# Masking the turned probabilities: Scalar copies them out of PSUM, Vector and GpSimd mask one half each

### Which function is being tuned?

```python
def _L0_attn_ref(x, w_qkv, w_out):
    ...
    scores = jnp.einsum('bhnqd,bhnkd->bhnqk', qb, k_kv) * scale      # k_kv: the block before, and the own block
    scores = jnp.where(_band_mask(nb), scores, NEG_INF)              # (tj >= ti + 1) & (tj <= ti + WIN)
    attn = jax.nn.softmax(scores, axis=-1)
    ob = jnp.einsum('bhnqk,bhnkd->bhnqd', attn, v_kv)
    ...
    return out @ w_out

x = x + _L0_attn_ref(_L0_cond_ref(x, cond_1024, L0_cond_weight), L0_attn_w_qkv, L0_attn_w_out)
x = x + _L0_ffn_ref(_L0_cond2_ref(x, cond_1024, L0_cond2_Wx, L0_cond2_Wh, L0_cond2_b), ...)
```

### Which lines change?

Scalar copies the turned bank into a new SBUF tile `turned`, at the head of each slot. Vector multiplies the tile by `own_mask` and GpSimd by `prev_mask`, each with a semaphore of its own in place of the shared `masked`. PE's next turn waits for the copy, its product with the values for both masks, and Scalar's next copy for both masks of the unit before. GpSimd's list is put in order as well: in slot s the mask of unit s - 4, then the product with the inverse sums of unit s - 1.

```diff
+    turned, _ = put("turned", [P, GH, P], x_at)
...
-        masked = sem("masked")
+        turned_out = sem("turned_out")
+        own_masked = sem("own_masked")
+        prev_masked = sem("prev_masked")
...
@@ gpsimd
-            for U in range(UNITS):
+            def prev_of(U):
+
+                gp.wait_ge(turned_out, U + 1)
+                gp.wait_ge(pv_done, CREDIT + U - 1)
+                nc.gpsimd.tensor_tensor(by_query(U, prev_T[U % 2]), by_query(U, turned), for_query(U, prev_mask),
+                                        ALU.mult).then_inc(prev_masked, 1)
+
+            def norm(U):
 
                 gp.wait_ge(inv_ready, U + 1)
                 nc.gpsimd.tensor_tensor(probs[U % 4][:, :, :], probs[U % 4][:, :, :],
                                         row_inv[:, U % 4, :].unsqueeze(2).to_broadcast([P, GH, P]),
                                         ALU.mult).then_inc(norm_done, 1)
 
+
+            for s in range(UNITS + LAG_T):
+                if s >= LAG_T:
+                    prev_of(s - LAG_T)
+                if 0 <= s - 1 < UNITS:
+                    norm(s - 1)
@@ scalar
             for s, row in enumerate(rows):
+                if 0 <= s - LAG_T < UNITS:
+                    U = s - LAG_T
+
+                    act.wait_ge(turn_done, CREDIT + U + 1)
+                    act.wait_ge(own_masked, U)
+                    act.wait_ge(prev_masked, U)
+                    nc.scalar.activation(turned[:, :, :], turn_bank, ACT.Copy).then_inc(turned_out, 1)
@@ vector, mask(U)
-                dve.wait_ge(turn_done, CREDIT + U + 1)
+                dve.wait_ge(turned_out, U + 1)
                 dve.wait_ge(pv_done, CREDIT + U - 1)
...
-                nc.vector.tensor_tensor(of_rows(own_T[U % 2][:, :, :]), of_rows(turn_bank), allowed(own_mask), ALU.mult)
-                nc.vector.tensor_tensor(of_rows(prev_T[U % 2][:, :, :]), of_rows(turn_bank), allowed(prev_mask), ALU.mult)\
-                    .then_inc(masked, 1)
+                nc.vector.tensor_tensor(by_query(U, own_T[U % 2]), by_query(U, turned), for_query(U, own_mask), ALU.mult)\
+                    .then_inc(own_masked, 1)
@@ tensor
             def turn_probs(U):
                 pe.wait_ge(norm_done, U + 1)
-                pe.wait_ge(masked, 1 + U)
+                pe.wait_ge(turned_out, U)
...
             def probs_v(U):
                 j, w = UNIT_LIST[U]
-                pe.wait_ge(masked, 1 + U + 1)
+                pe.wait_ge(own_masked, U + 1)
+                pe.wait_ge(prev_masked, U + 1)
```

More of the change, by code:

```diff
@@ L389, in block_of, with by_query, for_query @@
             return UNIT_LIST[U][0]
+        def by_query(U, t):
+            return t[:, :, :].rearrange("p r (g q) -> p (r g) q", q=WARM) if block_of(U) == 0 else t[:, :, :]
+        def for_query(U, mask):
+            return mask[:, P - WARM:P].unsqueeze(1).to_broadcast([P, GH * DC, WARM]) if block_of(U) == 0 else \
+                mask[:, :].unsqueeze(1).to_broadcast([P, GH, P])
         def units_through(j):
@@ L878, in then @@
                 dve.wait_ge(setup_dve, step[0])
-            dve.sem_inc(masked, 1)
             dve.sem_inc(o_ready, 1)
```

### What does the profiler show before the change?

One profiled execution on the slowest core, in us unless ns is written; L12 is line 12 of the kernel. 1 busy time (PEld: TensorE's weight loads), 2 busy tenths in 40 slices (PEclk: granted clock), 3 DMA queues, 4 the chain that ended last, 5 costly groups with the idle time before them and its releaser, 6 DMA issues.

```text
span 378.9 us, 7124 instructions; the slowest of 8 cores (376.8 to 378.9 us)
## 1 busy us (share of the span) xinstructions
PE 357.1 (94%) x2710; PEld 320.7 (85%) x2710; DVE 240.5 (63%) x750; ACT 179.0 (47%) x608; POOL 45.5 (12%) x56
## 2 busy tenths in 40 slices
PE   1999989999999998999999999999999999999992
PEld 0699868788878778999999999999998888888871
DVE  0675697558778632788888888888788732233222
ACT  1646546342454634655656556565665233223210
POOL 2800082121232420000000000000001400000000
PEclk9999999999999998999999999999999999999999
DMA  6975000000008800670000000000000000000003
GB/s 181 322 166 146 2 2 0 2 2 2 2 1 267 291 2 0 189 257 2 2 0 3 2 1 3 2 0 3 0 3 30 0 0 2 0 0 3 0 1 118
DMA packets 11385, 18.97 MB, mean 50 GB/s; under 512 B 3952, under 2 KB 3952, under 8 KB 10832
## 3 DMA queue, kind: packets, MB, share of 16 engines
q1 hardware_dynamic: 10464, 17.66, 15.0%
q10 hardware_dynamic: 800, 0.53, 0.5%
q0 software_dynamic: 80, 0.26, 0.2%
HBM read 17.40 MB, written 1.05 MB: 49 GB/s over the span
## 4 chain that ended last, share of the span: by engine, by line
PE 83%; DVE 6%; ACT 4%; issue 3%; DMA 2%; ACTq 0%; DVEq 0%
PE ps L1461 24%; PE ps L1256 12%; PE ps L1258 11%; PE ps L1257 11%; PE ps L1466 8%; PE ps L1393 3%; ACT probs L768 2%; DMA x_nat<-xseq 2%; PE ps L1422 2%; PE ps L1449 2%; PE ps L1335 1%; PE ps L1357 1%; PE ps L1331 1%; DVE row_max L986 1%; PE ps L1403 1%
## 5 line engine op out<-in xcount | busy, mean ns | idle before, releaser
L1461 PE MATMUL ps<-states,w_h_hi 128*128 128x228 f32 (+2 forms) x576 | 129.9, 326 | 0.1
L1466 PE MATMUL ps<-states,w_h_lo 128*128 128x114 f32 (+2 forms) x541 | 119.9, 222 | 0.0
L1461 PEld LDWEIGHTS ps<-states,w_h_hi 128*128 128x128 f32 x576 | 107.4, 191 | 0.2 <-DVE states L1061 0.2
L1466 PEld LDWEIGHTS ps<-states,w_h_lo 128*128 128x128 f32 x541 | 104.0, 192 | 0.0
L789 ACT ACTIVATE states<-pre 128x114 fp32r<-128x114 f32 (+2 forms) x144 | 43.0, 299 | 52.8 <-DVE pre L1054 46.9
L1061 DVE TENSOR_TENSOR states<-pre,states 128x114 fp32r<-128x114 f32 (+2 forms) x148 | 40.3, 273 | 14.8 <-ACT pre L792 10.4
L1048 DVE TENSOR_TENSOR pre<-ps,xp 128x114 f32<-128x114 f32 (+2 forms) x144 | 36.2, 271 | 11.0 <-PE ps L1466 10.8
L810 ACT ACTIVATE hid_tmp<-ps,b_T 128x206 f32<-128x206 f32 x32 | 16.8, 634 | 54.1 <-PE ps L1258 54.1
L792 ACT ACTIVATE pre<-pre 128x114 f32<-128x114 f32 (+2 forms) x144 | 40.5, 282 | 0.0
L768 ACT ACTIVATE probs<-ps,neg_max 128x128 f32<-128x128 f32 x68 | 24.0, 367 | 34.7 <-DVE neg_max L987 29.9
L1054 DVE TENSOR_TENSOR pre<-pre,ps 128x114 f32<-128x114 f32 (+2 forms) x144 | 38.4, 267 | 1.2
(11 more groups left out here) (208 smaller groups left out, 712.6 us busy)
## 6 DMA issues: line engine op xcount, KB each, us to landing
w_raw<-w SPq DMA_DIRECT2D x8, 1024.0 KB, 13.3
stage_probs<-w_cond SPq DMA_DIRECT2D x4, 256.0 KB, 8.3
stage_own<-w_qkv SPq DMA_DIRECT2D x1, 1024.0 KB, 10.8
stage_q<-w_qkv SPq DMA_DIRECT2D x1, 1024.0 KB, 13.2
stage_v<-w_qkv SPq DMA_DIRECT2D x1, 1024.0 KB, 15.5
stage_probs<-w_out SPq DMA_DIRECT2D x8, 128.0 KB, 3.7
stage_own<-w_x SPq DMA_DIRECT2D x1, 1024.0 KB, 8.7
w_h_raw<-w_h SPq DMA_DIRECT2D x1, 1024.0 KB, 8.0
```

The lines of the kernel that those rows point to most:

```text
L1461: nc.tensor.matmul(sums[m][:, :, cols], w_h_hi[:, k, m * P:(m + 1) * P], state(s, k, slice(0, 2), cols), start=(taken[m] == 0 and not lo_w ...
L1466: last = nc.tensor.matmul(sums[m][:, 0, cols], w_h_lo_sb[:, k, m * P:(m + 1) * P], state(s, k, 0, cols), start=False, stop=(taken[m] == DC))
```

### How fast was the old version?

| what | before |
|---|---|
| time, median of three runs | 380.57 us (379.73 to 381.33) |
| profiled execution: its time, and its span on the slowest core | 380.67 us, 378.9 us |
| PE busy over the span | 357.1 us (94%) |
| Vector (DVE) busy | 240.5 us (63%) |
| Scalar (ACT) busy | 179.0 us (47%) |
| GpSimd (POOL) busy | 45.5 us (12%) |
| 48 to 144 us: busy PE, DVE, ACT, POOL of 96 us | 90.25, 66.55, 44.59, 28.79 us |
| granted TensorE clock, 48 to 144 us | 1.00 |

### What happened to the run time?

Slower: a run takes 1.6% more time than it did.

The kernel became slower: 1.0155 times the time of before, with a 95% interval of 1.0101 to 1.0209. The two runs behind that ratio took 386.13 and 386.76 us, against 379.73 to 381.33 us before; two further runs, of 396 to 397 us, had a lower granted clock on some cores and are left out of the comparison. The profiled execution took 386.76 us, with a span of 385.1 us.

A forecast was written before the change was run, and what follows sets the result against it. The prediction took attention to be bound by Vector and Scalar until about 88 us, then mostly PE. 380.6 - 2.4 (early slots) + 0.4 (busy Scalar late) = 378.6 us, between 376.6 and 380.7.

The forecast's parts named there:

- What bounds the early part: Attention stage: Vector and Scalar bound it until about 88 us, 5.91 us per slot; behind 90 us mostly PE, 5.11 us.
- The two masks run beside each other at their own speeds: Attention slots: second mask, 0.60 us, leaves Vector; GpSimd's half takes 1.04 us, with almost a slot before its reader.
- GpSimd's half costs what its product costs: GpSimd's mask in each attention slot: estimated at 1.04 us, like its product.
- 2.4 us come back in the early part: Five pairs of masks in the early chain: two slots return 0.6 us each, three shorter ones about 0.4 us.
- 0.4 us are taken off for the late part: Behind 90 us: little won; 0.4 us added because Scalar is busy with recurrent weights and evictions.
- the mask hardly wait for the copy: Bound slots: Scalar, free from 73.72 us, copies until about 74.32, before Vector's mask at 74.62.
- The way to a slower kernel: Turn to product grows from 1.20 to 1.64 us; PE waiting in half of 17 units adds 4.0 us: 384.6 us.

### Why was the prediction wrong?

**What bounds the early part: right.** The prediction had the early part bound by Vector and Scalar, with 5.91 us per slot, and the later part by PE. In a run that differs from the changed kernel only in that Vector's mask reads PSUM again instead of Scalar's copy, with the waits that go with it (below: with the operand put back), an early slot came to 5.31 us (masks at 68.92 and 74.23 us), against a forecast of 5.3, and PE then bound the next ones, up to 105 us. Behind that PE was no longer the bound, as told below.

**The two masks run beside each other at their own speeds: wrong, and this is the main cause of the measured loss.** The forecast took Vector's mask as 0.60 us, as when it read PSUM, and GpSimd's half as 1.04 us, and put what they do to each other at nothing. But both now read two operands from SBUF at the same moment, and there Vector and GpSimd shut each other out: up to 1.77 us instead of 0.69 on Vector, up to 1.80 instead of 1.28 on GpSimd. With Vector's operand put back, PSUM in place of the copy, the kernel went from 1.0155 (1.0101 to 1.0209) to 1.0016 (1.0000 to 1.0032) times the time of before, about 5.3 us (0.0139 x 381 us). The profiles agree: counted from the first exponential, the eighth product with the values starts 3.55 us earlier (52.15 instead of 55.70 us) and the last 5.37 us earlier (85.23 instead of 90.60). Early on Vector is the one held up, and its slots grow; behind 105 us Vector starts first, by 0.04 us, and GpSimd is held up, so that PE's product waits for GpSimd's mask in six units, 4.6 us in all, where with the operand put back it waits in none. It is not the shared tile: in a kernel with both masks on Vector, one of them took 4.67 us beside a GpSimd subtraction on other tiles. The Trainium skill says the same in "SBUF — State Buffer", section "Who interferes with whom": an instruction of Vector with two SBUF inputs contends with one of GpSimd that reads SBUF, and one with at most one SBUF input does not, unless it runs in a mode in which Vector uses two ports. By the section "SBUF: two separate sides" of the same page of the Trainium skill, whichever of the two starts first holds the shared ports for the whole instruction. The traces agree on the two inputs and on the order: GpSimd first by 0.08 us leaves Vector 1.76 us, and Vector first by 0.04 us leaves GpSimd 1.80 us. On a single input they show both sides: a mask with one operand in PSUM took 0.68 us beside GpSimd's product, but in the kernel before a cast with one operand in SBUF took 1.59 us instead of 0.43 beside a GpSimd addition; whether that cast ran in such a mode, no run here shows.

The changed kernel also shows a lower granted clock of PE for a moment (us busy and count of PE, weight loads, Vector, Scalar and GpSimd per 4 us, then granted clock, DMA share and GB/s):

```profile
72.00:76.00 4.00, 2.42 (x30) 1.90 (x19) 1.71 (x6) 2.72 (x11) 1.11 (x2) 0.89 0.00 0
76.00:80.00 4.00, 4.00 (x31) 3.83 (x34) 3.30 (x6) 0.68 (x4) 1.76 (x2) 0.68 0.00 0
```

With the operand put back the clock stayed at 1.00 there. The chain of waits runs through Vector and Scalar at that time, and the slot behind it, at full clock, was no shorter (5.96 us from mask to mask, after 5.77), so the clock is not what made these slots long.

**GpSimd's half costs what its product costs: off in size.** Undisturbed, the mask takes 1.28 us, the product of the same shape 1.04 us.

**2.4 us come back in the early part: close in the sum, once the masks don't collide, and in part by luck.** With the operand put back, the first five masks span 20.40 us instead of 22.74, 2.34 us less. The forecast had five slots, two of 0.6 us and three of 0.4; between five masks there are four slots, and these returned 0.55, 0.60, 0.60 and 0.59 us. The first mask begins 0.46 us later, since it waits for the copy, and PE bounds what follows, so 1.49 us are left at the eighth product (52.15 us, against 53.64 before the change).

**0.4 us are taken off for the late part, where Scalar is busy: too little.** From the eighth to the last product the kernel with the operand put back takes 33.08 us (85.23 - 52.15) where the kernel before took 30.80: 2.28 us lost. In that stretch its chain runs in a ring: Vector's mask waits for Scalar's copy, the copy stands in Scalar's list behind the exponentials of the unit before, and these wait for Vector's maxima; 4.28 us per slot, even where PE alone would need less. The forecast let the mask hardly wait for the copy; in this run Vector stood idle for it 14.0 us in all. With both masks on Vector, so with a second mask in the ring, the slot was 4.89 us. That the ring makes up the whole 2.28 us is read from the chain and wasn't shown alone: when Vector's mask was freed from the copy by putting it ahead, GpSimd's path grew to 0.68 + 0.61 + 1.29 us, PE waited there, and the kernel took 383.38 us, 1.2 us more than with the copy first. The early gain of 1.49 us and this loss of 2.28 us nearly cancel, which is why the change without the collision is no gain either.

**The way to a slower kernel: the longer path from the turn to the product was named, at 384.6 us, but not what lengthened it.** That path does reach PE, yet with the mask at 1.8 us rather than the 1.04 assumed. Its 4.0 us, nine units of 0.44 us, come near the measured waits of 4.6 us by luck, as those are six units of 0.77 us; with the operand put back there is no such wait at all.

### What carries over to other kernels?

Before work moves from Vector to GpSimd, look at what Vector does at the same moment. Where it had two operands in SBUF while GpSimd read SBUF, the two ran nearly one after the other here (1.76 us for a mask of 0.69), and copying a PSUM bank to SBUF "to free Vector" created just that. Leaving one of Vector's operands in PSUM kept both at full speed and was worth about 5.3 us. And an engine that works its list in order lends its position to whoever waits for it: here a copy of 0.6 us behind the exponentials delayed the mask by the exponentials as well.

### What did the hardware show unexpectedly?

Operations of the same shape and engine differ: GpSimd's product of 128x512 took 1040 ns, its mask of 128x512 never under 1266 ns. Whether the operand's form makes that difference was not tried.

The engine that is held up does a small part of its own time before the other one ends: Vector's mask ended 0.55 us behind GpSimd's mask of 1.29 us and 0.55 us behind its subtraction of 4.56 us, where alone it takes 0.69 us.

The granted clock fell to the lower of its two levels, 1.2 of 2.4 GHz, in the middle of the stage after PE had stood idle: with both masks on Vector, PE was busy for 1.86 us between 116 and 120 us, and from 120 to 124 us it was granted 0.50, with 0.43 us from matmul to matmul of 128x512 in the chain in place of 0.23. In the changed kernel itself PE was busy for 2.42 us between 72 and 76 us and was granted 0.68 on average in the next 4 us. Not every idle stretch was followed by a fall: between 132 and 136 us PE of the changed kernel was busy for 2.81 us and kept 1.00. With both masks on Vector the slow matmuls stand in the chain of waits, so there the wait cost PE more than its own length.
